# A ViT block on eight cores: class-token scores with the parts moving, raw copies in a buffer of their own, x copied ahead of wqk, and another order

## The chip, the cores and the metric

One Trainium2 chip, all 8 cores. Each core works on one batch row of its own; nothing passes between cores, and the weights are the same on all. The metric is device time in microseconds of the slowest core. TensorE (PE) does the matrix products, VectorE (DVE) and ScalarE (ACT) read its results out of PSUM, GpSimd (POOL) helps on SBUF, and SyncE (SP) issues the transfers.

## What is computed

For each batch row: a token stage, a class token put in front, one attention block with 16 heads and one block of routed experts, both with a layer norm ahead and a residual.

```python
h = einsum('bhid,oi,od->bho', x, weighted_sum, weight)   # x: (8, 512, 256, 4) -> 512 tokens of 256
h = concatenate([cls_tok, h], axis=1)                    # 513 tokens
# attention, causal, 16 heads of 16
Q, K, V = heads(ln(h) @ WQ), heads(ln(h) @ WK), heads(ln(h) @ WV)
score = einsum('bhqd,bhkd->bhqk', Q, K) / sqrt(16) + mask
score = exp(score - max(score)); score = score / sum(score)
h = h + einsum('bhqk,bhkd->bhqd', score, V) @ WO
# experts: 8 of rank 64, the two with the largest weight per token
mw = softmax(ln(h) @ router_w + router_b) * top2_mask
mixed = einsum('bser,erf->bsf', einsum('bsh,ehr->bser', ln(h), w1) * mw, w2)
h = h + gelu(mixed) @ lin2_w + lin2_b
```

## The kernel before

**Numbers in two parts.** Most products are made from fp32 values split into a high part (fp32r) and the rest: `three` (L412) multiplies high by high, high by rest and rest by high. So nearly every operand has a copy (ACT makes the high part) and a subtraction (DVE or POOL makes the rest).

**The order.** One list, `SCHEDULE`, gives the order of all steps. It is woven from streams (`STREAMS`) by a string, `WEAVE`, of one letter for each step: each letter takes the next step of its stream. Every engine walks the same list and does its own part of each step, so a place in the list is a place in the queue of PE, ACT, DVE, POOL and SP at once. Semaphores do the rest.

**The head.** SP issues, in this order, ws, the x transfers (two of 256 KB, three of 512 KB with two tiles each), the class token, wqk, wv, w1, wo and the small ones. The steps `x(k)` (ACT, L896: high part of tile k), `rest(k)` (DVE, L1100: its rest), `wtok(d)` (DVE L1090 and ACT L892) and `rest_w(d)` (DVE, L1096) prepare the eight tiles and four weight slabs. `tok(pair, k)` are 6 products for one half of the tokens (pair) with tile k; it waits for `rest(k)` and for `rest_w(k // 2)`. When a half is complete, ACT copies it to `hn` (L900), DVE and POOL normalise it (`h`, `z`), PE transposes it (`zt`, L419) and ACT and DVE split it (L870, L1049). `high(w)` and `low(w)` split the weights; `high(0)` is wqk (ACT, L875). In the old list `high(0)` stands ahead of x(5), x(6) and x(7). `h(1)` on SP starts the transfers of w2 and lw, since these lie where x was.

**Queries and keys.** `qk(j, half)` are 6 products for 128 rows of Q or K and one half of the tokens; ACT and DVE write them as two parts into `parts` (L919, L1131). `stack(i)` rearranges them by products with `pick` (L485) for the row-tiled score products; DVE writes `ks` (L1138), ACT `qs` (L913). `kblk` is the class token's key, laid out as a block for each head, in two parts.

**Class-token scores.** `cs(p)` gives each token's score with the class token's key. With the parts as weights it comes out with the tokens on the partitions: for each of two tiles of 128 tokens and each of two blocks, three products of 16 moving columns. DVE copies the result to `cs` (L1155). `shift(p, hh)` takes the maximum of it and the row maxima.

**Maxima, exponentials, values.** `max` units (L554, L558 on PE; L1174 on DVE) find the row maxima of the scores, 26 units. `shifted` transposes them and SP sends them into `qs`. `exp` units (24) make the scores again (L577) and ACT writes exponentials to `pt` (L958), in `PT_SLOTS` = 7 slots used in turn; POOL masks the diagonal ones (L841). `pv` units (L596) multiply them by the values. An exponential u that reuses a slot waits on ACT for the pv unit of u - 7. `stack`, `max` and `exp` take turns on two double PSUM banks (`scores`); nearly all other results take turns on two single banks (`general`), each use waiting for the read of the one two before.

**FFN.** Half 0 is tokens 0 to 255 with the class token, half 1 the others. `router`, `logits`, `w1` and `tt` lead to `tT`; `mid(p, f)` are 12 products, `lin(p, f)` 6. For half 0 DVE copies each `mid` result to `raw` (L1268), and ACT does the gelu from there later (L1008). `raw_a` and `raw_b` share memory with `tT`'s second half: so `tt(1, t)` waits on ACT and DVE until all eight gelus of half 0 are done. `lgT` shares memory with `mT`.

Of the kernel before, what the change touches and what calls it, by code (L numbers as in the profile page):

```python
# [49 lines left out]
PT_SLOTS = 7  # L50
# [34 lines left out]
def ffn(p):  # L85
# [16 lines left out]
    "c": [("cs", 0), ("cs", 1), ("cat",), ("cwo",), ("zc2",), ("z2c",)],  # L102
# [107 lines left out]
def build(nc, xT, cls_tok, wrow, wsT, wqk, wv, wo, rw, rb, w1, w2, lw, lb, out):  # L210
    ctx = ExitStack()
    with ctx:
        def sb(name, shape, dt=F32):
            return ctx.enter_context(nc.sbuf_tensor(name, shape, dt))
# [34 lines left out]
        _, _, raw_a, _, raw_b, tm, tT_hi, tT_lo, aT, cmp1, cmp2, wqk_in, wqk_hi, wqk_lo, wv_in, wv_hi, wv_lo, zT_hi, zT_lo = overlay(  # L249
            [("over_tm", [P, 3, NE * RK], F32), ("over_tT_hi", [P, NC, WIDE], F32), ("raw_a", [P, NC, WIDE], F32), ("over_tT_lo", [P, NC, WIDE], F32), ("raw_b", [P, NC, WIDE], F32)],  # L250
# [11 lines left out]
        lgT, outT, mT = overlay([("lgT", [2 * NE, HALF + P], F32), ("outT", [P, HT, WIDE], F32)], [("mT", [2 * HH, 2, 2, HALF], F32)])  # L262
# [5 lines left out]

        hn = sb("hn", [P, NT + 1, D])
# [6 lines left out]
        kblk_hi, kblk_lo = sb("kblk_hi", [P, HT, NH], F32R), sb("kblk_lo", [P, HT, NH], F32R)  # L276
# [12 lines left out]
        lg = sb("lg", [P, 2, 3, NE])  # L289
# [89 lines left out]
        def half_tiles(p):  # L379
            return (2 * p, 2 * p + 1)  # L380
# [25 lines left out]
        def _(pe):  # L406
# [301 lines left out]
            does = {"warm": warm_step, "pad": pad, "fill": fill, "row": row, "stack": stack, "tok": tok, "zct": zct, "zt": zt, "qk": qk, "v": v, "ckv": ckv, "cat": cat, "cs": cs_step, "cwo": cwo,  # L708
# [151 lines left out]
        def _(act):  # L860
# [169 lines left out]
            does = {"stack": stack, "consts2": consts2, "wtok": wtok_step, "x": x, "h": h, "zct": zct, "zt": zt, "qk": qk, "v": v, "ckv": ckv, "high": high,  # L1030
# [7 lines left out]
        def _(dve):  # L1038
# [219 lines left out]
            def tt(p, t):  # L1258
                i, n = (2, 2) if t == CLS else (t % 2, P)
                cols = slice(P * i, P * i + n)  # L1260
                if p == 1:
                    dve.wait_ge(g_ready, NF)
                rest_of(("tt", p, t), tT_lo[:, p, :, cols], lambda ps: ps[:, 0:NC * n].rearrange("p (c t) -> p c t", c=NC), tT_hi[:, p, :, cols])

            def mid(p, f):
                if p == 0:
                    ps, free = general.written(dve, ("mid", 0, f))
                    V.tensor_copy(raw(f), ps[:, 0:WIDE]).then_inc(free, 1)  # L1268
                    return
                rest_g(p, f)  # L1270
# [6 lines left out]
            def gelu(f):  # L1277
# [3 lines left out]
                    "h": h, "z": z_step, "zct": zct, "zt": zt, "qk": qk, "kblk": kblk, "cs": cs_step, "cwo": cwo, "zc2": zc2, "z2c": z2c,  # L1281
# [38 lines left out]
```

## Time and profile before

| | us |
|---|---|
| median of 3 runs (157.17 to 159.81) | 157.91 |
| the profiled execution | 157.43 |
| its span on the slowest core (0) | 155.6 |
| spans of the other cores | 152.3 to 155.4 |
| PE busy | 136.1 (87%) |
| DVE busy | 93.0 (60%) |
| ACT busy | 75.4 (48%) |
| POOL busy | 41.9 (27%) |

The span is the time from the first to the last instruction of a core; the execution's own time also has what lies around that. Busy times are of core 0. Matmuls are pipelined, so two that follow each other overlap in the rows: the distance of their starts is what one costs.

### The profile page before, as it was taken

Reading aid. Unit: us, or ns where it says so; the run is one execution under the profiler, and the core shown is the slowest. Engines: PE = TensorE matmul, PEld = TensorE weight load, DVE = VectorE, ACT = ScalarE, POOL = GpSimd, SP = SyncE. Lnnn points to the kernel's source line nnn. Section 1 sums busy time; section 2 is a strip of 40 time slices with the busy share of each in tenths; the row PEclk is TensorE's granted clock in tenths of the full one; section 3 lists DMA queues with packets and bytes.
Section 4 is the critical chain, followed back from the end, with each engine's and each line's share of the span. In section 5 each row is a group of like instructions: output and inputs, shape, how many; then the busy total and the mean of one; then the engine's idle time right before and its main releaser. Section 6 shows DMA issues by size and latency. Waiting matters only on the chain.

```text
span 155.6 us, 2829 instructions; the slowest of 8 cores (152.3 to 155.6 us)
## 1 busy us (share of the span) xinstructions
PE 136.1 (87%) x1073; PEld 107.0 (69%) x1073; DVE 93.0 (60%) x210; ACT 75.4 (48%) x141; POOL 41.9 (27%) x61
## 2 busy tenths in 40 slices
PE   7789397598788987888999999999999999899992
PEld 3489296597455764355556646676899799799991
DVE  4865744565668394998789848465466546322220
ACT  2860902253442618328576867876415126253342
POOL 6402001110005173645408182892020060000000
PEclk9999969789999999999999999999999999999999
DMA  5899300799000000000000000000000000020001
GB/s 87 251 299 312 99 4 0 179 267 353 11 4 0 0 4 0 6 4 0 4 4 2 0 8 0 0 6 0 0 0 4 0 0 0 4 68 0 0 6 67
DMA packets 4768, 8.00 MB, mean 51 GB/s; under 512 B 721, under 2 KB 2961, under 8 KB 4754
## 3 DMA queue, kind: packets, MB, share of 16 engines
q1 hardware_dynamic: 4752, 7.81, 17.3%
q8 instruction: 9, 0.15, 0.4%
q14 instruction: 5, 0.04, 0.1%
q10 hardware_dynamic: 2, 0.00, 0.0%
HBM read 7.22 MB, written 0.53 MB: 50 GB/s over the span
## 4 chain that ended last, share of the span: by engine, by line
PE 64%; DVE 15%; DMA 7%; ACT 5%; issue 4%; SPq 2%; POOL 0%; ACTq 0%; DVEq 0%
PE bank L412 30%; DVE top L1174 9%; PE double L412 9%; DMA wqk_in<-in_wqk 7%; PE double L577 5%; PE bank L596 4%; PE bank L419 4%; PE bank L529 3%; PE double L558 3%; ACT pt L958 3%; PE double L485 2%; PE double L554 2%; DVE tT_lo L1049 1%; DVE ks L1138 1%; SPq L721 1%
## 5 line engine op out<-in xcount | busy, mean ns | idle before, releaser
L1174 DVE TENSOR_REDUCE top<-double 128x2 f32<-128x768 f32 (+3 forms) x22 | 23.8, 1123 | 4.5 <-PE double L558 4.4
L958 ACT ACTIVATE pt<-double 128x1024 f32<-128x1024 f32 (+1 forms) x24 | 20.3, 883 | 9.9 <-PE double L577 9.8
L1275 DVE TENSOR_TENSOR g_lo<-g,g_hi 128x258 fp32r<-128x258 f32 (+1 forms) x16 | 6.7, 424 | 15.9 <-ACT g_hi L1020 14.5
L412 PE MATMUL bank<-tT_hi,w_hi 128*128 128x258 f32 (+1 forms) x48 | 14.3, 298 | 0.4 <-DVE raw_b L1268 0.3
L773 POOL TENSOR_TENSOR rstd<-veps,minus_half 128x2 f32<-128x2 f32 (+1 forms) x6 | 4.4, 734 | 37.9 <-DVE veps L1059 37.9
L412 PE MATMUL bank<-wtok_hi,x_hi 128*128 128x256 f32 x32 | 10.7, 334 | 4.3 <-DVE x_lo L1100 4.3
L841 POOL TENSOR_SCALAR_AFFINE_SELECT pt<-pt 128x512 f32<-128x512 f32 x16 | 10.1, 647 | 15.2 <-ACT pt L958 15.2
L412 PE MATMUL bank<-tT_lo,w_hi 128*128 128x258 f32 (+1 forms) x48 | 13.6, 283 | 0.0
L412 PE MATMUL bank<-tT_hi,w_lo 128*128 128x258 f32 (+1 forms) x48 | 13.5, 282 | 0.0
L793 POOL TENSOR_TENSOR w_lo<-w_raw,w_hi 128x512 fp32r<-128x512 f32 x8 | 10.1, 1274 | 7.8 <-ACT w_hi L875 7.2
L577 PE MATMUL double<-qs,ks 64*128 64x256 f32 (+1 forms) x96 | 9.7, 302 | 2.2 <-DVE top L1174 1.7
L596 PE MATMUL bank<-pt,va 128*32 128x256 f32 (+1 forms) x192 | 11.4, 350 | 0.0
L577 PEld LDWEIGHTS double<-qs,ks 64*128 64x128 f32 x96 | 6.9, 185 | 6.4 <-DVE top L1174 2.6
L412 PEld LDWEIGHTS bank<-wtok_hi,x_hi 128*128 128x128 f32 x32 | 7.6, 238 | 5.2 <-issue 5.2
L558 PE MATMUL double<-ks,qs 64*128 64x128 f32 (+3 forms) x64 | 10.9, 388 | 0.0
L412 PE MATMUL bank<-wtok_lo,x_hi 128*128 128x256 f32 x32 | 10.5, 327 | 0.0
L412 PE MATMUL bank<-wtok_hi,x_lo 128*128 128x256 f32 x32 | 10.4, 324 | 0.0
L412 PEld LDWEIGHTS bank<-tT_hi,w_hi 128*128 128x128 f32 x48 | 9.1, 189 | 1.3 <-DVE raw_b L1268 0.7
L554 PE MATMUL double<-maskq,identb 128*128 128x128 bf16 (+2 forms) x44 | 7.1, 243 | 2.4 <-DVE top L1174 1.9
L412 PEld LDWEIGHTS bank<-tT_lo,w_hi 128*128 128x128 f32 x48 | 9.1, 189 | 0.0
L412 PEld LDWEIGHTS bank<-tT_hi,w_lo 128*128 128x128 f32 x48 | 9.1, 189 | 0.0
L913 ACT ACTIVATE qs<-double 128x1024 fp32r<-128x1024 f32 x4 | 4.1, 1026 | 7.6 <-PE double L485 7.6
(192 smaller groups left out, 356.0 us busy)
## 6 DMA issues: line engine op xcount, KB each, us to landing
w_raw<-in_w SPq DMA_DIRECT2D x1, 2048.0 KB, 10.7
x_raw<-in_x SPq DMA_DIRECT2D x3, 512.0 KB, 8.0
lw_raw<-in_lw SPq DMA_DIRECT2D x1, 1024.0 KB, 14.0
x_raw<-in_x SPq DMA_DIRECT2D x2, 256.0 KB, 5.5
wqk_in<-in_wqk SPq DMA_DIRECT2D x1, 512.0 KB, 11.0
w_in<-in_w SPq DMA_DIRECT2D x1, 512.0 KB, 11.5
out_h<-outT SPq DMA_DIRECT2D x2, 129.0 KB, 2.2
ws_sb<-in_ws SPq DMA_DIRECT2D x1, 256.0 KB, 3.4
```

The costliest lines, as they stand in the source:

```text
L412: ins = T.matmul(ps, lhs(a), rhs(b), start=first and i == 0, stop=last and i == len(products) - 1, skip_group_check=True)
L419: ins = T.transpose(dst(ps), src, ident[0:n, 0:n])
L529: ins = T.matmul(ps[:, D * i:D * (i + 1)], aT[:, k, i * P:(i + 1) * P], wo_sb[:, k, :], start=(k == 0 and i == 0), stop=(k == HT - 1), ski ...
L554: T.matmul(ps[:, e, 0:w * n].rearrange("p (h n) -> p h n", h=w)[:, :, n - P:n], identb[:, :], maskq[:, :].rearrange("p (a n) -> p a n", a= ...
L558: ins = T.matmul(ps[:, e, i * n:(i + 1) * n], qs[rows_of(e), s0 + i, qt * P:(qt + 1) * P], ks[rows_of(e), s0 + i, 0:n], start=False, stop= ...
L577: ins = T.matmul(ps[:, e, i * n:(i + 1) * n], ks[rows_of(e), 2 * g + i, kt * P:(kt + 1) * P], qs[rows_of(e), 2 * g + i, q0:q0 + n], start= ...
L596: ins = T.matmul(ps[32 * j:32 * j + 32, q0:HALF], va[:, kt, 4 * g + j, :], pt[:, slot, e, i * n:(i + 1) * n], start=(kt == 0), stop=last, ...
L793: G.tensor_tensor(cut(rest), cut(loaded), cut(high).bitcast(F32), ALU.subtract).then_inc(w_part if part == 0 else w_split, 1)
L841: G.affine_select(out=tiles, in_=tiles, compare_op=ALU.is_ge, fill=0.0, base=0, pattern=[[0, 2], [0, 2], [1, P]], channel_multiplier=-1).t ...
L958: A.activation(pt[:, u % PT_SLOTS, :, 0:n], ps[:, :, 0:n], ACT.Exp, scale=DK ** -0.5).then_inc(free, 1)
L1174: V.tensor_reduce(dst, ps[:, :, 0:w * n].rearrange("p e (s n) -> p e s n", s=w), AX_X, ALU.max).then_inc(free, 1)
L1275: V.tensor_tensor(g_lo[:, slot, 0:n], g[:, slot, 0:n], g_hi[:, slot, 0:n].bitcast(F32), ALU.subtract).then_inc(g_lo_ready, 1)
```

## The change

- `cs(p)` has `kblk` as weights (both parts side by side in one tile) and the parts moving: for each block one product with 2 x 16 weight columns and 256 moving columns on the high parts, and one with 16 weight columns on the rest. The result lies the other way round, [32, 256]. ACT copies it to `csT`; a new step `cst(p)` turns it back by two transposes on PE, and DVE adds the two halves while it writes `cs`.
- `raw` is a buffer of its own. `tt(1, t)` no longer waits for the gelus of half 0. `lgT` has a place of its own too, and ACT's two waits for the transfers of `mT` in `router(0)` go.
- `pt` has 5 slots instead of 7, which makes room for `raw`.
- `WEAVE` is new throughout. x(5), x(6) and x(7) come ahead of `high(0)`; in the head the tokens' first half is finished earlier against the second; the order among `max`, `exp`, `pv` and the steps around them changes; the one `fill` product goes.

```diff
-PT_SLOTS = 7
+PT_SLOTS = 5
-    "c": [("cs", 0), ("cs", 1), ("cat",), ("cwo",), ("zc2",), ("z2c",)],
+    "c": [("cs", 0), ("cst", 0), ("cs", 1), ("cst", 1), ("cat",), ("cwo",), ("zc2",), ("z2c",)],
 WEAVE = """
-gggwgwgoxo kxkKwxrrKr xkxkKKruKk ohkxkwxkul hrxKoKKrrr lzzuzzjzjj hjzluujjcq
-qjjmlmhmql mvqhcmsmmv mmAAlDAsmc mmmahmmamA macAAaamaA saAaamaamh amcBaaaBaa
-amBaabBlmm amhcahBBbm bbbBBbsbaa bbbbaBlbBa aBBlaBlBhb bbbBBbbbaa fabbbbbabb
-bbMfbMbfMM bMfbfMfbMb Mbfffffbff fbbfffffff ffffffffff fffff
+gggxwxogxx rgxowKrxkr worrrxxkxk krrhouKkkk lukzKKKzhl uKKzzKljzj jzhljuujjc
+qhcqjjlmhm hcmqqmvsmm mAvmAlmAam amsmchlmcm acAAmhamaa aAmAsamamA ahcaamaBaa
+aaBamaBamc ammhaBBmbb BbbmbabsaB BbaBBabbaB BabblBBblb baaBBbbabb bbbbblabbf
+bbbMbMfbMb MMfbfMbffM bfMffbffbf bfbfffffff ffffffffff ffffff
 """
...
+        raw = sb("raw", [P, NF, WIDE])
-        kblk_hi, kblk_lo = sb("kblk_hi", [P, HT, NH], F32R), sb("kblk_lo", [P, HT, NH], F32R)
+        kblk, csT = sb("kblk", [P, HT, 2, NH], F32R), sb("csT", [2 * NH, 2, HALF])
...
                 ps, full = general.use(pe, ("cs", p))
-                for i, t in enumerate(half_tiles(p)):
-                    for j in range(HT):
-                        ins = three(ps[:, NH * i:NH * (i + 1)], ((0, kblk_hi), (0, kblk_lo), (1, kblk_hi)),
-                                    lambda a: parts[:, a, j, t * P:(t + 1) * P], lambda b: b[:, j, :], i == 0 and j == 0, j == HT - 1)
+                for j in range(HT):
+                    T.matmul(ps[0:2 * NH, 0:HALF], kblk[:, j, :, :].rearrange("p l h -> p (l h)"), parts[:, 0, j, HALF * p:HALF * (p + 1)],
+                             start=(j == 0), stop=(j == HT - 1))
+                for j in range(HT):
+                    ins = T.matmul(ps[0:NH, 0:HALF], kblk[:, j, 0, :], parts[:, 1, j, HALF * p:HALF * (p + 1)],
+                                   start=False, stop=(j == HT - 1), skip_group_check=True)
                 ins.then_inc(full, 1)
+
+            def cst(p):
+                general.taken(pe, ("cs", p))
+                transposes(general, ("cst", p), [
+                    (lambda ps, i=i: ps[:, 2 * NH * i:2 * NH * (i + 1)], csT[:, p, P * i:P * (i + 1)]) for i in range(2)])
...
+            def cs_step(p):
+                copy(("cs", p), csT[:, p, :], lambda ps: ps[0:2 * NH, 0:HALF])
...
-                    for hh in range(2):
-                        act.wait_ge(shift_in[0][hh], 32)
...
-                if p == 1:
-                    act.wait_ge(g_ready, NF)
...
-            def cs_step(p):
-                ps, free = general.written(dve, ("cs", p))
-                V.tensor_copy(cs[:, 2 * p:2 * p + 2, :], ps[:, 0:2 * NH].rearrange("p (t h) -> p t h", h=NH)).then_inc(free, 1)
+            def cst(p):
+                ps, free = general.written(dve, ("cst", p))
+                V.tensor_reduce(cs[:, 2 * p:2 * p + 2, :], ps[:, 0:4 * NH].rearrange("p (t l h) -> p t h l", l=2, h=NH), AX_X, ALU.add).then_inc(free, 1)
...
-                if p == 1:
-                    dve.wait_ge(g_ready, NF)
```

Read out, the two orders of the head, from the first token product on (h, z, zt: the copy, the norm and the transposes of a half):

```
before: tok00 x1 tok01 tok10 wtok2 x2 rest0 rest1 tok11 rest2 x3 tok02 x4 tok03 tok12 tok13 rest3 cls1 tok14 tok04 rest_w2 high0
        tok05 x5 tok06 wtok3 x6 tok07 zc1 low0 high1 rest4 x7 tok15 rest_w3 tok16 tok17 rest5 rest6 rest7 low1 h0 z0 zct zt0 h1 ...
after:  x0 wtok1 rest_w0 row2 x1 x2 rest0 row3 x3 rest_w1 wtok2 tok10 rest1 x4 tok00 rest2 wtok3 rest_w2 rest3 rest4 rest5 x5 x6 tok01
        x7 tok02 tok03 rest6 rest7 high0 rest_w3 cls1 tok11 tok04 tok05 tok06 low0 zc1 tok07 h0 tok12 tok13 tok14 z0 high1 low1 zct
        tok15 tok16 zt0 h1 tok17 ...
```

## Rows read from the trace of the kernel before

**Rows 1.** All cores: span, mean granted clock.

```profile
core 0: 155.6 us, clock 0.977
...
core 4: 154.8 us, clock 0.985
```

**Rows 2.** The page's 40 slices of core 0, 3.89 us each.

```profile
PE   7789397598788987888999999999999999899992
...
PEclk9999969789999999999999999999999999999999
```

**Rows 3.** The chain of waits: start, length, what.

```profile
4.40 11.03 DMA wqk_in<-in_wqk
...
16.54 1.22 DVE wqk_lo L1106
...
142.37 1.43 PE double L412 x12
```

**Rows 4.** Timeline of ACT in the head: start, length; idle before it.

```profile
6.70 1.30 ACT L896 ACTIVATE x_hi<-x_raw 128x512 fp32r<-128x512 f32 x2 [0.36 <-DMA x_raw<-in_x]
...
15.45 1.06 ACT L875 ACTIVATE wqk_hi<-wqk_in 128x1024 fp32r<-128x1024 f32 x1 [4.12 <-DMA wqk_in<-in_wqk]
...
23.87 0.60 ACT L900 ACTIVATE hn<-bank 128x512 f32<-128x512 f32 x1 [4.76 <-PE bank L412]
```

**Rows 5.** Timeline of DVE and PE in the head.

```profile
7.58 1.28 DVE L1100 TENSOR_TENSOR x_lo<-x_raw,x_hi 128x512 fp32r<-128x512 f32 x2
...
8.41 0.55 PE L412 MATMUL bank<-wtok_hi,x_hi 128*128 128x256 f32 x1 [1.76 <-DVE x_lo L1100]
...
18.52 0.39 PE L412 MATMUL bank<-wtok_hi,x_hi 128*128 128x256 f32 x1 [2.59 <-DVE x_lo L1100]
...
29.48 0.56 PE L412 MATMUL bank<-zT_hi,wqk_hi 128*128 128x256 f32 x1 [1.46 <-issue]
...
35.81 0.35 PE L412 MATMUL bank<-zT_hi,wqk_hi 128*128 128x256 f32 x1 [0.69 <-DVE zT_lo L1049]
```

**Rows 6.** The tile x_raw: its five transfers.

```profile
DMA to landing us min/median/max: 5.4/6.5/9.2
```

**Rows 7.** Timeline of PE, `cs(0)`: the first and the last of 12.

```profile
37.31 0.17 PE L412 MATMUL bank<-kblk_hi,parts 128*128 128x16 f32 x1
...
38.45 0.26 PE L412 MATMUL bank<-kblk_hi,parts 128*128 128x16 f32 x1
```

**Rows 8.** Timeline of PE and ACT: `router(1)`, `logits(1)`, a copy of 16x256.

```profile
120.70 0.40 PE L640 MATMUL bank<-z2T_hi,rw_both 128*16 128x256 f32 x2
120.94 0.39 PE L642 MATMUL bank<-z2T_lo,rw_both 128*8 128x256 f32 x2
...
123.02 0.29 PE L419 MATMUL bank<-ident,lgT 16*128 16x16 f32 x2
...
54.92 0.37 ACT L865 ACTIVATE mT<-bank 16x256 f32<-16x256 f32 x1 [0.95 <-PE bank L419]
```

**Rows 9.** Timeline of PE, `stack(1)`.

```profile
40.76 1.19 PE L485 MATMUL double<-parts,pick 64*128 64x512 f32 x8 [0.92 <-DVE ks L1138]
```

**Rows 10.** Timeline of DVE: the first maxima, and seven in a row.

```profile
44.93 3.49 DVE L1174 TENSOR_REDUCE top<-double 128x8 f32<-128x1024 f32 x3 [0.21 <-PE double L558]
...
61.88 7.48 DVE L1174 TENSOR_REDUCE top<-double 128x2 f32<-128x768 f32 x7 [1.96 <-PE double L558]
```

**Rows 11.** The page's groups: busy, mean ns; idle before, releaser.

```profile
L958 ACT ACTIVATE pt<-double 128x1024 f32<-128x1024 f32 (+1 forms) x24 | 20.3, 883 | 9.9 <-PE double L577 9.8
...
L596 PE MATMUL bank<-pt,va 128*32 128x256 f32 (+1 forms) x192 | 11.4, 350 | 0.0
```

**Rows 12.** Timeline of PE: the first product of `mid(1, 0)`.

```profile
133.84 0.36 PE L412 MATMUL double<-tT_hi,w_hi 128*128 128x256 f32 x1 [0.61 <-DVE tT_lo L1049]
```

**Rows 13.** Core 4: the first x copies on ACT, the first maximum on DVE.

```profile
7.37 1.34 ACT L896 ACTIVATE x_hi<-x_raw 128x512 fp32r<-128x512 f32 x2 [1.03 <-DMA x_raw<-in_x]
...
43.14 3.48 DVE L1174 TENSOR_REDUCE top<-double 128x8 f32<-128x1024 f32 x3 [0.20 <-PE double L558]
```

More of the change, by code:

```diff
@@ L127 @@
 WEAVE = """
-gggwgwgoxo kxkKwxrrKr xkxkKKruKk ohkxkwxkul hrxKoKKrrr lzzuzzjzjj hjzluujjcq
-qjjmlmhmql mvqhcmsmmv mmAAlDAsmc mmmahmmamA macAAaamaA saAaamaamh amcBaaaBaa
-amBaabBlmm amhcahBBbm bbbBBbsbaa bbbbaBlbBa aBBlaBlBhb bbbBBbbbaa fabbbbbabb
-bbMfbMbfMM bMfbfMfbMb Mbfffffbff fbbfffffff ffffffffff fffff
+gggwxwogxx rgxowKrxkr worrrxxkxk krrhouKkkk lukzKKKzhl uKKzzKljzj jzhljuujjc
+qhcqjjlmhm hcmqqmvsmm mAvmAlmAam amsmchlmcm acAAmhamaa aAmAsamamA ahcaamaBaa
+aaBamaBamc ammhaBBmbb BbbmbabsaB BbaBBabbaB BabblBBblb baaBBbbabb bbbbblabbf
+bbbMbMfbMb MMfbfMbffM bfMffbffbf bfbfffffff ffffffffff ffffff
 """
@@ L247, in build @@
             [("w2_hi", [P, NC, F], F32R), ("w2_lo", [P, NC, F], F32R), ("lw_hi", [P, NF, D], F32R), ("lw_lo", [P, NF, D], F32R)])
-        _, _, raw_a, _, raw_b, tm, tT_hi, tT_lo, aT, cmp1, cmp2, wqk_in, wqk_hi, wqk_lo, wv_in, wv_hi, wv_lo, zT_hi, zT_lo = overlay(
-            [("over_tm", [P, 3, NE * RK], F32), ("over_tT_hi", [P, NC, WIDE], F32), ("raw_a", [P, NC, WIDE], F32), ("over_tT_lo", [P, NC, WIDE], F32), ("raw_b", [P, NC, WIDE], F32)],
+        tm, tT_hi, tT_lo, aT, cmp1, cmp2, wqk_in, wqk_hi, wqk_lo, wv_in, wv_hi, wv_lo, zT_hi, zT_lo = overlay(
             [("tm", [P, 3, NE * RK], F32), ("tT_hi", [P, 2, NC, WIDE], F32R), ("tT_lo", [P, 2, NC, WIDE], F32R),
@@ L260, in build @@
         ws_sb, ones_row, at = overlay([("ws_sb", [P, HT, D], F32), ("ones_row", [P, P], F32)], [("at", [P, NT, D], F32)])
-        lgT, outT, mT = overlay([("lgT", [2 * NE, HALF + P], F32), ("outT", [P, HT, WIDE], F32)], [("mT", [2 * HH, 2, 2, HALF], F32)])
+        outT, mT = overlay([("outT", [P, HT, WIDE], F32)], [("mT", [2 * HH, 2, 2, HALF], F32)])
         w1_in, wtok, g, g_hi, g_lo = overlay(
@@ L288, in build @@
         minus_ones = sb("minus_ones", [P, 1])
-        lg = sb("lg", [P, 2, 3, NE])
+        lg, lgT = sb("lg", [P, 2, 3, NE]), sb("lgT", [2 * NE, HALF + P])
         lmax, lsum = sb("lmax", [P, 3]), sb("lsum", [P, 3])
@@ L387, in columns @@
             return WIDE if p == 0 else HALF
-        def raw(f):
-            return (raw_a if f < NC else raw_b)[:, f % NC, :]
         def mid_ring(p, f):
@@ L707, in _ @@
             warmed, open_group = [], []
-            does = {"warm": warm_step, "pad": pad, "fill": fill, "row": row, "stack": stack, "tok": tok, "zct": zct, "zt": zt, "qk": qk, "v": v, "ckv": ckv, "cat": cat, "cs": cs_step, "cwo": cwo,
+            does = {"warm": warm_step, "pad": pad, "fill": fill, "row": row, "stack": stack, "tok": tok, "zct": zct, "zt": zt, "qk": qk, "v": v, "ckv": ckv, "cat": cat, "cs": cs_step, "cst": cst, "cwo": cwo,
                     "z2c": z2c, "max": max_unit, "shifted": shifted, "exp": exp_unit, "pv": pv, "back": back, "att": att, "wo": wo_step,
@@ L1007, in gelu @@
                 general.taken(act, ("mid", 0, f))
-                A.activation(g[:, slot, :], raw(f), ACT.Gelu).then_inc(g_ready, 1)
+                A.activation(g[:, slot, :], raw[:, f, :], ACT.Gelu).then_inc(g_ready, 1)
                 act.wait_ge(g_ready, f + 1)
@@ L1028, in store @@
                     A.activation(outT[:, o, 0:n], ffn_sums[p][o][:, 0:n], ACT.Identity, bias=lb_sb[:, o:o + 1]).then_inc(out_ready, 1)
-            does = {"stack": stack, "consts2": consts2, "wtok": wtok_step, "x": x, "h": h, "zct": zct, "zt": zt, "qk": qk, "v": v, "ckv": ckv, "high": high,
+            does = {"stack": stack, "consts2": consts2, "wtok": wtok_step, "x": x, "h": h, "zct": zct, "zt": zt, "qk": qk, "v": v, "ckv": ckv, "cs": cs_step, "high": high,
                     "cat": cat, "z2c": z2c, "shifted": shifted, "exp": exp_unit, "sum": sum_step, "att": att, "zt2": zt2, "router": router, "logits": logits,
@@ L1138, in stack, with kblk_step @@
                 V.tensor_scalar(ks[:, PAIRS * (i // 2) + i % 2:PAIRS * (i // 2) + PAIRS:2, :], ps[:, :, :], minus_ones[:, 0:1], None, ALU.add).then_inc(free, 1)
-            def kblk():
+            def kblk_step():
                 for j in range(HT):
@@ L1145, in kblk @@
                 for j in range(HT):
-                    ins = V.tensor_scalar(kblk_hi[:, j, :], headmask[:, j, :], kc[:, j:j + 1], None, ALU.mult)
+                    ins = V.tensor_scalar(kblk[:, j, 0, :], headmask[:, j, :], kc[:, j:j + 1], None, ALU.mult)
                 step(ins)
                 for j in range(HT):
-                    ins = V.scalar_tensor_tensor(out=kblk_lo[:, j, :], in0=headmask[:, j, :], scalar=kc[:, j:j + 1],
-                                                 in1=kblk_hi[:, j, :].bitcast(F32), op0=ALU.mult, op1=ALU.subtract)
+                    ins = V.scalar_tensor_tensor(out=kblk[:, j, 1, :], in0=headmask[:, j, :], scalar=kc[:, j:j + 1],
+                                                 in1=kblk[:, j, 0, :].bitcast(F32), op0=ALU.mult, op1=ALU.subtract)
                 ins.then_inc(kblk_ready, 1)
-            def cs_step(p):
-                ps, free = general.written(dve, ("cs", p))
-                V.tensor_copy(cs[:, 2 * p:2 * p + 2, :], ps[:, 0:2 * NH].rearrange("p (t h) -> p t h", h=NH)).then_inc(free, 1)
+            def cst(p):
+                ps, free = general.written(dve, ("cst", p))
+                V.tensor_reduce(cs[:, 2 * p:2 * p + 2, :], ps[:, 0:4 * NH].rearrange("p (t l h) -> p t h l", l=2, h=NH), AX_X, ALU.add).then_inc(free, 1)
             def cwo():
@@ L1267, in mid @@
                     ps, free = general.written(dve, ("mid", 0, f))
-                    V.tensor_copy(raw(f), ps[:, 0:WIDE]).then_inc(free, 1)
+                    V.tensor_copy(raw[:, f, :], ps[:, 0:WIDE]).then_inc(free, 1)
                     return
@@ L1280, in _ @@
             does = {"stack": stack, "consts2": consts2, "cls1": cls1, "zc1": zc1, "wtok": wtok_step, "rest_w": rest_w, "rest": rest, "low": low,
-                    "h": h, "z": z_step, "zct": zct, "zt": zt, "qk": qk, "kblk": kblk, "cs": cs_step, "cwo": cwo, "zc2": zc2, "z2c": z2c,
+                    "h": h, "z": z_step, "zct": zct, "zt": zt, "qk": qk, "kblk": kblk_step, "cst": cst, "cwo": cwo, "zc2": zc2, "z2c": z2c,
                     "max": max_unit, "shift": shift, "div": div, "wo": wo_step, "z2": z2, "zt2": zt2, "logits": logits, "w1": w1_step,
```

## The prediction

> **What bounds the kernel now.** I read the cores first [rows 1]: the slowest, core 0, has a span of 155.6 us and a mean granted clock of 0.977. Then the 40 slices [rows 2]: from about 97 us (slice 25) to the end PE is at 8 to 9 tenths or more with one exception, so there only less PE work or a filled gap can help. Before that it is not full. The weakest slices lie at 16 to 20 us (a 3) and 27 to 31 us (a 5), and there or just behind the PEclk line has its only low digits (6, then 7 and 8): PE went idle, and the products that followed ran for a while at the half clock (1.2 GHz).
>
> The chain of waits says why. One single transfer is on it: wqk, issued at 4.40 and 11.03 us under way, so there at 15.43 [rows 3]. ACT's order has the copy of wqk (`high(0)`) ahead of x(5), x(6), x(7). After x(4) it waited 4.12 us for wqk, with x(5) queued behind [rows 4]. PE ran the token products (8 units of 6) from 8.41 on and then stood 2.59 us for a low part of x [rows 5]. The first half of the tokens was copied out at 23.87 [rows 4], the first product with wqk began at 29.48 and the first one of the second half at 35.81 [rows 5]. From 44.93 the row maxima (L1174) and the exponentials share two double banks, and DVE, ACT and PE wait for each other in turn [rows 9, 10]. From 108 us on PE does the FFN's products at 1.43 us for 12 [rows 3].
>
> **The head: x ahead of wqk.** The arithmetic is the same; only the places in the order change. No transfer is issued earlier, so what counts is whether x was there. SP issues in order and the x transfers stand ahead of wqk, whose issue began at 4.40; the slowest x transfer took 9.2 us [rows 6]. The last one is in by 13.6 at the latest.
>
> Now the new order from the top. x(0)'s copy ends at 6.70 + 0.64 = 7.34 [rows 4]. From there DVE has 13 operations without another waiting long: rest 0 to 7, rest_w 1 to 3 and wtok 2 and 3. Two such take 1.28 us [rows 5]; I take 0.66 each, 8.6 us together, so the last (`rest_w(3)`, which tok(0,6) needs) ends at 15.95. PE has the same number of units ahead of that, eight, from 8.2 on. In before these ran from 8.41 to 15.93 (18.52 less 2.59, [rows 5]) including the slow start, so PE is there at about the same moment. Then tok(0,6) and tok(0,7) are 12 products, 1.43 us [rows 3], with 0.3 us of latency at both ends: the first half's sum is full at 17.7 instead of 23.87, a gain of 6.2 us.
>
> From that copy to the first wqk product took 5.61 us [rows 4, 5]. Now wqk's own low part stands in DVE's way less (it is done by 18), but zt(0) stands behind more token products on PE; I take 5.9, so 23.6. wqk is there at 15.43, its split 2.3 us later, so it is no new wait. From there to qk(0,1) took 6.33 us, the first part of it at half clock. Five units of 6 products (4 qk, ckv) are 3.6 us at the full rate, the transposes of zt(1) 0.6, the wait for them 0.7: 4.9, so 28.5 instead of 35.81. The transfers of w2 and lw (SP, `h(1)`) start at the end of all tokens: before, 18 products behind 23.7, so 25.8; now 36 products and six transposes behind 17.5, about 22.8, so 3.0 us earlier; ACT's first copy of w2 comes behind the first maximum.
>
> **The class-token scores.** Before, each of the two `cs` units is 12 products of 16 columns with 128 columns of weights, from 37.31 to 38.64 (38.45 + 0.19): 1.33 us [rows 7]. After, it is 4 products with 256 moving columns and weights of 32 or 16. The trace has this shape exactly in router(1): two with 16 weight columns at 120.70, two with 8, done at 1.33 past 120, so 0.6 us [rows 8]. Added are two transposes (the like for lgT: 0.29, [rows 8]), ACT's copy of 32x256 (the like for mT: 0.37, [rows 8]) and a DVE reduction instead of a DVE copy of the same input columns, at no difference. PE: 0.9 us instead of 1.33 for each half. Each adds a wait of PE for ACT's copy. `cst(0)` stands behind stack(0), whose 8 products cover a copy of 0.37, and ahead of stack(1), where PE waited 0.92 us for DVE's ks anyway [rows 9]; `cst(1)` stands in a run of seven maxima that DVE bounds. Behind each on PE stand stack(1) and the next maxima, so if the cover were gone, ACT's 0.37 and the 0.29 would be paid, twice 0.66. So cs(0) brings 1.33 - 0.6 = 0.7 on the path: from qk(0,1) to the first maximum 44.93 - 35.81 = 9.1 becomes 8.4, and the maxima begin at 28.5 + 8.4 = 36.9, **8.0 us earlier** on core 0.
>
> The Trainium skill, "TensorE: Matmul & The Clock Gate", Part 4 (PE-mode transpose), speaks against this part: it gives some 275 ns for one transpose in a kernel, and this change adds four. The trace has two small ones in 0.29 us [rows 8]. By the page PE would save 0.2 us per half instead of 0.4, and if neither pair were hidden the forecast would be about half a us higher.
>
> **The middle, from the first maximum to the FFN.** The same 26 maxima and 24 exponentials go through the same two banks in another order, and the trace cannot show that order. What it shows: seven maxima in 7.48 us with 1.96 us of idle DVE before them [rows 10]; there the new order puts pv(0,0,0) and pv(0,0,1) (a pv unit is 11.4 / 24 = 0.48 us of PE, [rows 11]) and has one exponential fewer in front, so I take 0.9 of the 1.96. cs(1) brings 0.4. Against it stand 0.3 for the new place of `cwo` among maxima. The value: -1.0. The end on the good side: all of PE's unused time in slices 11 to 18, 16 tenths of 3.89 us, 6.2 us [rows 2]. The bad end is the exp buffers: 5 slots for 7, so exponential u waits for value product u - 5. In the old order at least five schedule steps lay between all such pairs; in the new one, five exponentials ((1,1,1), (1,2,3), (1,3,1), (1,3,2), (1,3,3)) have their value product at most 4 steps ahead, or just behind. ACT then holds up its queue (sums, tT copies) for one pv unit each: 5 x 0.48 = +2.4. I take the small value, since ACT idles 9.9 us before these operations now [rows 11].
>
> **The tail.** With raw in its own buffer tT of the second half no longer waits for the last gelu, and both tt units stand further ahead of mid(1,0). PE's wait for tT_lo there was 0.61 us [rows 12]; it goes: -0.6. Bounds 0 and -1.0 (with smaller gaps beside it). lgT in a place of its own takes two waits from ACT that had long been met: nothing.
>
> **The sum.** Core 0: 155.6 - 8.0 - 1.0 - 0.6 = 146.0. But core 0 had more slow-clock time than most, so another core will be last. Core 4 had its first x at 7.37, 0.67 later than core 0, and from its first maximum at 43.14 to its end (154.8) it needs 111.7 [rows 1, 13]. New: 36.9 + 0.67 + 111.7 - 1.6 = 147.7. The profiled execution took 157.43 for a span of 155.6, so 1.8 lies outside: **149.5 us**. The median shown is 0.5 above that execution, which I leave inside the range.
>
> **Rivals.** *The clock falls again.* A pause of about 0.8 us is left ahead of qk(0,0), with transposes around it. In before, larger ones (2.59, 1.46) were followed by the half clock; one of 0.92 at 39.8 us was not [rows 2, 5, 9]. If it falls once, some 15 products cost double, 15 x 0.12 = 1.8: 151.3. *Order and slots cost.* The middle goes to +2.4 instead of -1.0: 152.9. *A large part of the head is lost behind it*, since the maxima wait for something that did not move with the tokens (weights' transfers, POOL's low parts): only the 3.0 us by which these transfers start earlier remain: 157.4 - 3.0 = 154.4, at the edge of no change. For: POOL's low parts are tied to maxima. Against: no w2 wait shows in the chain. *The other side, slower:* five slots throttle all 19 exponentials that reuse one. The gain is 7.9; it is gone when each holds the path for 7.9 / 19 = 0.42 us, nearly a pv unit, and slower by over 2% (3.2 us more) at 0.58 us: 161. Against it: only five have so little distance.
>
> **How the numbers follow.** Forecast 0.60 (own range 147 to 151), clock 0.16, order and slots 0.13, head lost 0.07, slower 0.04. The range takes the likeliest, the clock case and order and slots up to their bound, and on the good side 3.0 of the 5.2 that the middle could still give: 146.5 to 153.2. About 2% is what a measurement of this kernel tells from no change; that border is 154.8. Below it lie the first three and a part of the fourth: faster 0.90, same 0.06, slower 0.04.
>
> **What would show it.** First hn copy on core 0 near 17.7, first qk product near 23.6, first maximum near 37, no low digits of PEclk after 15 us; cs in 4 products and 0.6 us; no wait of PE for tT_lo before mid(1,0). Wrong it would be if PE idles longer between 40 and 100 us than before, with ACT's exponentials waiting for L596, or if PEclk is low again behind the tokens.

## The result and the profile after

The kernel after takes 150.81 us (median; 150.66 to 150.91), the kernel before 157.77 in the same comparison: a ratio of 0.957 (95% interval 0.954 to 0.960), 7 us faster. The forecast was 149.5 with a range of 146.5 to 153.2. The profiled execution took 150.77 us, 1.8 of it outside the span, as before. In some executions of some kernels below several cores of a die ran at a lower granted clock (0.81 for 4 to 15 us in the profiled ones); the ratios leave out executions that this made longer, and such a core is not called clean.

The cores of the kernel after (span, mean granted clock); [rows 1] are those of before:

```profile
core 0: 146.1 us, clock 0.998
core 1: 146.5 us, clock 0.995
core 2: 148.2 us, clock 0.987
core 3: 149.0 us, clock 0.977
core 4: 145.5 us, clock 1.000
core 5: 148.7 us, clock 0.977
core 6: 146.6 us, clock 0.997
core 7: 146.8 us, clock 0.998
```

Core 0 came out at 146.1 where 146.0 was forecast. But another core is last, core 3, and by 2.9 us instead of the 1.7 that the forecast gave core 4. Its page shows where to look (40 slices of 3.73 us; [rows 2] before):

```profile
PE   6879998878979799999998989999999999999992
...
PEclk9999999996899969999999999999999999999999
```

The low digits of before, behind the tokens, are gone. There are new ones, at 33 to 41 us and at 52 to 56 us. First core 0, which has none. ACT, PE and DVE on the way to the first maximum, answering to [rows 4, 5, 7, 9, 10]:

```profile
17.45 0.60 ACT L903 ACTIVATE hn<-bank 128x512 f32<-128x512 f32 x1 [2.10 <-PE bank L408]
```

```profile
23.12 0.36 PE L408 MATMUL bank<-zT_hi,wqk_hi 128*128 128x256 f32 x1 [0.75 <-issue]
...
28.05 0.36 PE L408 MATMUL bank<-zT_hi,wqk_hi 128*128 128x256 f32 x1
...
29.55 0.39 PE L516 MATMUL bank<-parts,kblk 128*32 128x256 f32 x2
29.78 0.39 PE L519 MATMUL bank<-parts,kblk 128*16 128x256 f32 x2
30.84 1.20 PE L481 MATMUL double<-parts,pick 64*128 64x512 f32 x8 [0.67 <-DVE parts L1133]
31.97 0.30 PE L415 MATMUL bank<-ident,csT 32*128 32x32 f32 x2
32.96 1.20 PE L481 MATMUL double<-parts,pick 64*128 64x512 f32 x8 [0.68 <-DVE ks L1140]
```

```profile
30.17 0.42 DVE L1133 TENSOR_TENSOR parts<-double,parts 128x256 fp32r<-128x256 f32 x1 [0.29 <-ACT parts L922]
...
37.13 1.23 DVE L1176 TENSOR_REDUCE top<-double 128x8 f32<-128x1024 f32 x1 [0.21 <-PE double L561]
```

The head is where it was forecast: 17.45, 23.12, 28.05 and 37.13 against 17.7, 23.6, 28.5 and 36.9. One wait is new: PE stands 0.67 us ahead of `stack(0)` (L481) for the low part that DVE ends at 30.59. In before no wait is listed there; `cs(0)` filled the time until DVE's part was done (37.92 + 0.42 = 38.34):

```profile
37.92 0.42 DVE L1131 TENSOR_TENSOR parts<-double,parts 128x256 fp32r<-128x256 f32 x1 [0.29 <-ACT parts L919]
```

```profile
38.64 1.20 PE L485 MATMUL double<-parts,pick 64*128 64x512 f32 x8
```

Core 0 by stretches:

| stretch | before | after | forecast |
|---|---|---|---|
| start to first maximum | 44.93 | 37.13 | 36.9 |
| first maximum to `mid(0,0)` | 63.2 | 61.7 | 62.2 |
| `mid(0,0)` to `mid(1,0)` on PE | 25.71 | 24.96 | 25.1 |
| `mid(1,0)` to the end | 21.8 | 22.3 | 21.8 |

Part of the first row is clock. Core 0 of before ran at half clock (1.2 GHz) from 18.7 to 22.1 and from 28.9 to 32.4 us, core 0 of after nowhere. Core 1 had no such stretch in either kernel, and its first maximum came from 41.57 to 36.97: by that, an estimate, some 3 of core 0's 7.8 us are the clock that no longer fell there, and 4.6 the new order and scores.

Now core 3, whose x(4) landed late: ACT copies it at 12.39, on core 0 at 10.37.

```profile
12.39 0.63 ACT L899 ACTIVATE x_hi<-x_raw 128x512 fp32r<-128x512 f32 x1 [1.81 <-DMA x_raw<-in_x]
```

Its hn copy is at 18.38, 0.9 behind core 0's. Its first maximum is at 39.45, 2.3 behind, and its `mid(0,0)` at 102.47, 3.6 behind. The windows of both (length, then busy time and count of PE, PEld, DVE, ACT, POOL; granted clock, DMA share, GB/s); core 3:

```profile
30.00:35.00 5.00, 3.65 (x27) 2.71 (x28) 2.68 (x7) 2.97 (x5) 0.00 (x0) 0.96 0.98 295
35.00:40.00 5.00, 5.00 (x32) 3.61 (x28) 2.55 (x4) 3.15 (x6) 1.28 (x1) 0.70 0.25 83
...
45.00:50.00 5.00, 4.34 (x36) 2.97 (x36) 3.28 (x7) 2.10 (x4) 0.65 (x1) 1.00 0.01 3
50.00:55.00 5.00, 4.68 (x28) 3.70 (x26) 2.59 (x6) 1.80 (x3) 0.67 (x1) 0.67 0.00 2
```

and core 0:

```profile
30.00:35.00 5.00, 3.65 (x26) 2.42 (x24) 3.11 (x4) 3.28 (x5) 0.87 (x1) 1.00 0.98 279
35.00:40.00 5.00, 4.64 (x37) 2.91 (x36) 3.73 (x6) 3.14 (x6) 1.98 (x3) 1.00 0.20 66
...
50.00:55.00 5.00, 4.79 (x49) 2.65 (x47) 2.73 (x6) 2.42 (x5) 3.69 (x4) 1.00 0.00 0
```

Core 3 ran two stretches at the half clock, 34.6 to 38.0 us and 51.7 to 55.1 us; core 5 shows the same, core 2 one at 48.8 to 52.2 us, the other five none until their products end. The first lies behind PE's two waits in the stack stage, 1.35 of the 5 us from 30 to 35 in which PE was not busy. Core 0 has the same waits and the same 3.65 us, and its clock stayed: the rows do not show why it falls on one core and not on another. Of core 3's 2.9 us, 0.9 are its late x, 1.4 the first stretch and 1.3 the second; 0.7 came back behind `mid(0,0)`.

The groups that answer to [rows 11] (busy, mean ns; idle before):

```profile
L961 ACT ACTIVATE pt<-double 128x1024 f32<-128x1024 f32 (+1 forms) x24 | 20.5, 881 | 13.6 <-PE double L580 13.3
...
L599 PE MATMUL bank<-pt,va 128*32 128x256 f32 (+1 forms) x192 | 11.6, 351 | 0.0
```

The rows are core 3's; core 0 has 13.6 too, 13.4 of it ended by L580. ACT waits longer for scores than before (13.6 against 9.9); L599, the products that free the exponential slots, can have ended 0.3 us of that at most, since the scores of L580 ended 13.3.

### The profile page after: what moved, and what is told of

It is laid out like the page before. It is cut to its first block, busy times and chain, and to the rows that moved or that the text cites. A ratio compares the mean times of both kernels' runs of the same rounds, so it can differ in the third digit from the quotient of the medians.

```text
span 149.0 us, 2806 instructions; the slowest of 8 cores (145.5 to 149.0 us)
## 1 busy us (share of the span) xinstructions
PE 136.1 (91%) x1061; PEld 105.8 (71%) x1061; DVE 91.7 (61%) x210; ACT 76.9 (52%) x143; POOL 42.5 (29%) x61
## 4 chain that ended last, share of the span: by engine, by line
PE 71%; DVE 15%; DMA 5%; ACT 2%; issue 2%; SPq 1%; POOL 0%; ACTq 0%; DVEq 0%
PE bank L408 35%; PE double L408 10%; DVE top L1176 10%; PE bank L599 5%; PE bank L415 5%; PE double L580 5%; DMA x_raw<-in_x 4%; PE double L561 3%; PE double L481 3%; PE bank L532 2%; PE double L557 2%; DVE ks L1140 2%; DMA qs<-mT 1%; ACT pt L961 1%; DVE raw L1268 1%
## 5 line engine op out<-in xcount | busy, mean ns | idle before, releaser
L961 ACT ACTIVATE pt<-double 128x1024 f32<-128x1024 f32 (+1 forms) x24 | 20.5, 881 | 13.6 <-PE double L580 13.3
L599 PE MATMUL bank<-pt,va 128*32 128x256 f32 (+1 forms) x192 | 11.6, 351 | 0.0
L580 PE MATMUL double<-qs,ks 64*128 64x256 f32 (+1 forms) x96 | 10.2, 312 | 1.3 <-DVE top L1176 0.8
L580 PEld LDWEIGHTS double<-qs,ks 64*128 64x128 f32 x96 | 7.0, 190 | 5.6 <-issue 2.8
L481 PE MATMUL double<-parts,pick 64*128 64x512 f32 x32 | 5.7, 461 | 2.4 <-DVE ks L1140 1.1
## 6 DMA issues: line engine op xcount, KB each, us to landing
lw_raw<-in_lw SPq DMA_DIRECT2D x1, 1024.0 KB, 13.4
```

The costliest lines, as they stand in the source:

```text
L481: ins = T.matmul(ps[:, u, :], pick[rows_of(u), which, b, :], parts[rows_of(u), part, tile, :], start=(part == 0), stop=(part == 1))
L580: ins = T.matmul(ps[:, e, i * n:(i + 1) * n], ks[rows_of(e), 2 * g + i, kt * P:(kt + 1) * P], qs[rows_of(e), 2 * g + i, q0:q0 + n], start= ...
L599: ins = T.matmul(ps[32 * j:32 * j + 32, q0:HALF], va[:, kt, 4 * g + j, :], pt[:, slot, e, i * n:(i + 1) * n], start=(kt == 0), stop=last, ...
L961: A.activation(pt[:, u % PT_SLOTS, :, 0:n], ps[:, :, 0:n], ACT.Exp, scale=DK ** -0.5).then_inc(free, 1)
```

## The experiments

Landmarks are read per core. "Clean" is a core whose granted clock shows no drop in the stretch that is read. Of the head the median over the eight cores of the first hn copy is given: before 22.0, after 17.5.

**x first, undone and alone.** In the kernel after, wqk's copy goes back ahead of x(5):

```diff
+move(('high', 0), after=('rest', 5))
```

> The changed kernel with one step moved back: ACT copies wqk ahead of x(5), x(6), x(7) again. Theory (most of the gain is that these x copies no longer stand behind the wait for wqk): the first half of the tokens is full about 4 us later again, near 21.5 us, PE pauses over 2 us ahead of that, and the time is 154 to 157 us. Rival (the gain comes from the rest of the new order): 150 to 152 us.

Measured: 153.66 us, ratio 0.978 (0.972 to 0.984). The hn copy is at 21.8 and the first maxima lie at 40.4 to 43.7: before, they lay at 41.6 to 44.9, after at 36.6 to 39.5. Most of the head's gain is lost, but only about 3 us of the time. The half clock sits elsewhere: six of eight cores have it once from 17 to 25 us, and of all only one has it later. The time just missed the theory's 154 to 157. On core 6, without half clock, the first maximum is at 40.38, 3.3 later than on core 0 of the kernel after; the six with half clock in the head have it at 41.3 to 43.7.

The same step alone, in the kernel before:

```diff
+move(('high', 0), after=('x', 7))
+move(('high', 1), after=('high', 0))
+move(('low', 0), after=('rest', 7))
```

> The kernel before with its order changed in one point alone: the copies of wqk and wv come after x(7), and DVE's low part of wqk after rest(7). Theory: the first half of the tokens is full near 18 us instead of 23.9, and the time is 151 to 153.5 us. Rival (without the rest of the new order the x copies are hidden behind something else): over 156 us.

Measured: ratio 0.989 (0.986 to 0.993), 1.7 us, hn copy at 20.5. The theory missed: a wait took the place of the one removed. DVE (first fence) and ACT (second) on core 2:

```profile
11.98 0.43 DVE L1065 BATCH_NORM_STATS2 stats<-hn 128x6 f32<-128x256 f32 x1 [1.40 <-DMA hn<-in_cls_tok]
...
13.33 0.68 DVE L1101 TENSOR_TENSOR wtok<-double,ws_sb 128x512 f32<-128x512 f32 x1
```

```profile
14.05 0.63 ACT L903 ACTIVATE wtok_hi<-wtok 128x512 fp32r<-128x512 f32 x1 [2.24 <-DVE wtok L1101]
14.59 1.14 ACT L907 ACTIVATE x_hi<-x_raw 128x512 fp32r<-128x512 f32 x2
```

DVE waits for the class token's transfer; `wtok(3)` is queued behind it, ACT's copy of wtok behind that, and x(6) and x(7) behind the copy. The kernel after has `cls1` behind all x. So that was moved too, with wv's copy and low part behind z(0) (the moves of wqk's two steps stay):

```diff
...
+move(('high', 1), after=('z', 0))
+move(('low', 1), after=('z', 0))
...
+move(('cls1',), after=('rest', 7))
+move(('zc1',), after=('low', 0))
```

> The kernel before with its old class-token scores, old buffers (seven exponential slots) and old order from the first key products on; in the head the wqk copy goes behind x(7), the class token's own steps behind rest(7), and the copy of the value weights behind z(0). Theory (the head's gain is made by two moves together, x ahead of wqk and the class token out of the way): first hn copy at 17.3 to 18.3 us on core 0, first maximum at 36.8 to 37.8 (45 before), 152.5 to 155 us with what the cores lose to the half clock. Rival (the head needs the rest of the new order too, as the run with x alone lets one think): hn copy at 19.5 or later, 155 to 157 us.

Measured: ratio 0.976 (0.967 to 0.985), hn copy still at 20.4. The rival held for the head; the two times in the ratio, 154.1 and 154.3, lie in the theory's range. Three cores have a half-clock stretch behind their hn copy, where the run with x first alone has six. The head's waits are gone: the only one listed on PE from 5 us to the copy is the first, and core 0's copy came at

```profile
20.27 0.60 ACT L914 ACTIVATE hn<-bank 128x512 f32<-128x512 f32 x1 [5.04 <-PE bank L426]
```

PE itself is now the limit: thirteen units of six products stand ahead of the end of the first half's sum, ten in the kernel after. So the second half's units went back too:

```diff
+move(('tok', 1, 4), after=('h', 0))   # and (1, 3), (1, 2)
+move(('tok', 1, 7), after=('z', 0))   # and (1, 6), (1, 5)
```

> The kernel of the run with x and the class token (old scores of the class token, old buffers, old order behind the head), and in its head six of the second half's token units moved too: tok(1,2) to tok(1,4) behind tok(0,7) and h(0), tok(1,5) to tok(1,7) behind z(0), as in the kernel after. There PE was busy from 8.4 us on without a pause, with 13 units ahead of the end of the first half's sum against 10 in the kernel after. Theory (PE's own order is the rest of the head's gain): three units of 0.72 less, first hn copy at 17.3 to 18.6, first maximum at 36.8 to 38.0 on cores without half clock there, undisturbed cores 148.5 to 149.5, time 152 to 154. Rival (something else of the new head is needed): hn at 19.4 or later, 154 to 155.5.

Measured: hn copy at 17.6 (17.2 to 18.5), as in the kernel after, so the theory holds for the head. Core 4, clean, has its first maximum at 38.03 and a span of 148.6. The time, 154.69 us against 157.78, is not used; cores 0 to 3 have a granted clock of 0.81 from 17 to 33 us. In this order of the moves 4.4 us of the head came as 1.5 for x first, 0.1 for the class token and 2.8 for PE's order; and with that order but wqk's copy ahead of x(5) it was 21.8, in the first experiment. PE's order alone in the kernel before was not tried.

**The class token's scores, alone and undone.** In the kernel before, with cst behind `stack(0)` and behind max (0,4,4):

```diff
-    ins = three(ps[:, NH * i:NH * (i + 1)], ((0, kblk_hi), (0, kblk_lo), (1, kblk_hi)), ...)
+    T.matmul(ps[0:2 * NH, 0:HALF], kblk[:, j, :, :]..., parts[:, 0, j, ...], ...)
+    T.matmul(ps[0:NH, 0:HALF], kblk[:, j, 0, :], parts[:, 1, j, ...], ...)
```

> The kernel before with the new class-token scores alone (parts moving, turned back by PE), their second step behind stack(0) and behind the maximum (0,4,4). The prediction's step: 0.7 us of it reach the path ahead of the maxima and 0.4 the middle, 156.4 to 157.0 against 157.6. What the kernel after showed: stack(0) waits for the low parts of the half's q and k anyway, so products saved ahead of it bring 0 to 0.3 us there: 157.3 to 157.9. Rival against both: the added transposes, at the 0.275 us each that one page states, lie open and it gets slower, 158 or more.

Measured: ratio 1.002 (0.998 to 1.006). Nothing, as the second theory had it: from qk(0,1) to the first maximum 9.08 us on core 3, before 9.12; from there to `mid(0,0)` 63.2, before 63.2. Core 3's PE:

```profile
34.85 0.40 PE L530 MATMUL bank<-parts,kblk 128*32 128x256 f32 x2
35.08 0.40 PE L533 MATMUL bank<-parts,kblk 128*16 128x256 f32 x2
36.14 1.20 PE L495 MATMUL double<-parts,pick 64*128 64x512 f32 x8 [0.66 <-DVE parts L1151]
```

The 0.7 us saved are PE's wait now. Then the kernel after with the old scores:

```diff
-SCHEDULE = schedule()
+SCHEDULE = [s for s in schedule() if s[0] != "cst"]
...   # and cs of before
```

> The kernel after with the class token's scores as before (parts as weights, 12 products for each half, no copy and no turning back); order, head and buffers are those of after. Prediction's step: the new form brings 0.7 on the way to the first maximum and 0.4 in the middle, so without it 151.9. Theory now (both halves' saving goes into waits for DVE's low parts and maxima): from qk(0,1) to the first maximum 9.1 to 9.4 as with the new form, from the first maximum to mid(0,0) 61.7 to 62.1 on undisturbed cores, 150.4 to 151.2 us. Rival: the longer products keep PE busier where its clock fell, so the half clock at 34 to 38 us goes and it gets faster, 149.2 to 150.2.

Measured: 153.60, ratio 0.978 (0.971 to 0.984), 2.9 us slower than the kernel after; all three missed the time. On core 5, clean, the path ahead of the first maximum is as expected (28.81 to 37.95, 9.14), and the middle takes 62.3 instead of 61.7. Behind cs(1)'s twelve products stands the next wait for a maximum, 0.85 us, where the kernel after has 0.32 and 0.31. PE of core 5:

```profile
38.62 0.28 PE L408 MATMUL bank<-kblk_hi,parts 128*128 128x16 f32 x1
...
39.87 0.26 PE L408 MATMUL bank<-kblk_hi,parts 128*128 128x16 f32 x1
...
42.13 0.73 PE L481 MATMUL double<-parts,pick 64*128 64x512 f32 x4 [0.85 <-DVE top L1166]
```

So 0.6 of the 2.9 are path. The clock fell more, not less. The slowest core, 1, also has a granted clock of 0.81 from 19 to 34 us; without such cores the slowest is core 6 with 151.2, 2.2 more than core 3 of the kernel after. Core 6's windows:

```profile
40.00:45.00 5.00, 4.53 (x20) 2.21 (x20) 3.06 (x3) 1.02 (x1) 2.27 (x2) 0.50 0.00 0
45.00:50.00 5.00, 5.00 (x28) 3.57 (x24) 1.16 (x5) 2.09 (x4) 0.41 (x1) 0.54 0.00 0
```

Core 6 ran at half clock from 39 to 49 us and again from 53 to 56, core 7 from 45 to 48; between 39 and 48 us no core of the kernel after does. Whether the products with 16 moving columns or the longer wait behind them set it off was not separated.

**The order of the middle and the slots.** The kernel after with its head, scores, buffers and five slots, but the old order from the first maximum on:

```diff
...   # HEAD: the new order up to the first max; WEAVE: the old one
+SCHEDULE = HEAD + [s for s in schedule() if s not in HEAD and s != ("fill",)]
+SCHEDULE.insert(SCHEDULE.index(("max", 2, 3, 1)) + 1, ("cst", 1))
```

> The changed kernel (its buffers, its class-token scores, 5 slots) with the new order up to the first maximum and the order of the kernel before from there on. Theory (the new order of maxima, exponentials and values brings 1 to 2 us): 152 to 153 us. Rival one (with 5 slots the old order, made for 7, stalls): over 154 us. Rival two (the order of the middle brings nothing): 150.8 us.

Measured: ratio 0.978 (0.971 to 0.984), from times of 152.9 to 154.4. On clean cores (1 and 7) the middle takes 63.3 us: as much as before with seven slots (63.2), and 1.6 more than with the new order. So the new order brings what the middle gained, the theory's 1 to 2 us, and five slots cost nothing that can be seen. The time lies mostly above the theory's 152 to 153, since the slowest cores lose more at half clock as well (core 0 from 57 to 67 us).

**The tail.** The kernel with eleven dummy products (below), with the waits for the last gelu and gelu(7)'s old place put back (in the new order gelu(7) stands behind `tt` on ACT, where the wait would never end):

```diff
+if p == 1:
+    act.wait_ge(g_ready, NF)     # and on DVE
...
+SCHEDULE.remove(('gelu', 7))
+SCHEDULE.insert(SCHEDULE.index(('gelu', 6)) + 1, ('gelu', 7))
```

> The kernel with eleven dummy products (149.0 us, no half clock) with the waits of before put back: the copies of tT of the second half wait for the last gelu on ACT and DVE, and gelu(7) stands ahead of them in the order. Theory (the own buffer for the raw copies removes PE's wait ahead of mid(1,0), which was 0.2 of the way from mid(0,0) to the end on core 0 of the kernel after): the wait for tT_lo is back at 0.3 to 0.7 us, 149.2 to 149.6. Prediction's size: +0.6, 149.6. Rival (PE has other work to bridge it, and the own buffer pays nothing): 148.8 to 149.1.

Measured: 150.62, against 149.01 without. Cores 0 to 3 have a granted clock of 0.81 from 17 to 32 us, so a later stretch is read: from `mid(0,0)` to `mid(1,0)` 25.8 to 25.9 us on all cores against 24.9, +0.9. The sign is the theory's, the size above its 0.3 to 0.7. The wait itself on core 4 (first fence); and on core 1 of the run with the old middle, which has the own buffer and no wait for gelu but the old order (second):

```profile
124.68 0.36 PE L416 MATMUL double<-tT_hi,w_hi 128*128 128x256 f32 x1 [1.05 <-DVE tT_lo L1067]
```

```profile
126.12 0.36 PE L418 MATMUL double<-tT_hi,w_hi 128*128 128x256 f32 x1 [0.55 <-DVE tT_lo L1061]
```

With the new order but these waits and gelu(7)'s place it is 1.05, with the buffer alone 0.55, before it was 0.61 [rows 12], and with both none is listed. The tail's gain needs both: in the old order gelu(7) stands ahead of `tt` in ACT's queue anyway.

**PE kept busy.** The theory for core 3 is that PE's short waits let the clock fall. A step of dummy products into a bank that no one reads was put into them:

```diff
+def busy(n):
+    pe.wait_ge(h_ready, 2)
+    for _ in range(n):
+        T.matmul(bank[2][:, :], warm[:, :], zeros(4), start=True, stop=True)
```

First seventeen, in eight places:

> The changed kernel with 17 products of zeros put into PE's waits between cs(0) and exp(0,0,0), written to a bank that is free there; nothing reads them. Theory (the slowest cores lose 2 to 3 us since PE's pauses there are followed by stretches at the half clock): no low granted clock between 30 and 56 us on any core, slowest span 146.5 to 147.5, time 148.3 to 149.3 us. Rival (the slowest cores are late for another cause, such as a late x transfer): slowest span and time as in the changed kernel, 150.8, or later by up to 1 us for the added products.

Measured: 149.34, ratio 0.952 (0.948 to 0.956), no half clock on any core from 15 us to the end of its products, slowest span 147.5. The theory held. Then eleven in five places, six in two, and the kernel after again beside the eleven:

> The kernel after with eleven dummy products of 512 columns instead of the seventeen of the run before, where PE waits for DVE: three behind cs(0), three behind cst(0), two behind max(1,0,2), one behind stack(2), two behind max(1,4,2). Theory (a few products in the longest waits are enough to keep the full clock): no half clock from 15 us on on any core, slowest span at 147.5 or less, 148.8 to 149.5 us; the middle on an undisturbed core at 62.0 instead of the 62.35 with seventeen. Rival (the stretch behind stack(2) and (3) needs all of them): a half-clock stretch at 49 to 55 us is back on some cores, 149.8 to 150.8.

> The kernel after with six dummy products alone, three behind cs(0) and three behind cst(0), in PE's two waits of 0.67 and 0.68 us in the stack stage; those among the maxima are left out. Theory (a half-clock stretch follows the waits just ahead of it, so each place needs its own cover): no half clock at 34 to 38 us on any core, the stretch at 48 to 55 us still there on some, 149.3 to 150.5 us. Rival (one cover early is enough, as the second stretch is a consequence of the first): no half clock at all from 33 us on, 148.5 to 149.1 us.

> The kernel after unchanged, so that it stands beside the one with dummy products on the same chip: 150.5 to 151.1 us, half clock at 34 to 38 or 48 to 55 us on the slowest cores.

Measured: eleven give 149.01 (148.81 to 149.57), ratio 0.944 (0.939 to 0.949); the kernel after on the same chip 150.73 (149.57 to 151.29), 0.954 (0.948 to 0.960). The slowest execution with eleven is as fast as the fastest without. Eleven show no half clock on any core until its products end, and the middle takes 61.9 instead of 61.7. Core 3 with eleven:

```profile
30.00:35.00 5.00, 4.99 (x35) 2.95 (x33) 2.69 (x7) 3.02 (x5) 0.00 (x0) 1.00 0.95 291
...
50.00:55.00 5.00, 4.79 (x48) 3.20 (x48) 2.55 (x7) 3.14 (x4) 2.44 (x3) 1.00 0.00 0
```

Its slowest core is at 147.2 though its x is as late as core 3's was (hn copy at 18.34). Six, all in the stack stage, give 149.2 (0.946, 0.940 to 0.952). No core has the first stretch; three have the second at 49 to 53 us, one at 42 to 46. But this second trace of the kernel after has no first stretch either, only the second on five cores. So the mean granted clocks of all executions are read: cores with two stretches have 0.977, with one 0.987 or 0.988. In seven of ten executions of the kernel after one to four cores have 0.977, with six products none in any of six. With six, 0.988 stands on one to four cores each time; with eleven or seventeen no core has it. So six take the first stretch away and leave the second, and each place needs its own cover. The kernel with eleven products is the fastest here; it is not told from the six or the seventeen by these intervals.

## Why the prediction came out as it did

- **The head** (forecast 8.0 on core 0, measured 7.8) came as worked out: the same DVE and PE counts, and no wait for wqk. What the steps did not split off is the clock, some 3 us of it (a core without half clock gains 4.6); nor did they say that x ahead of wqk alone moves the hn copy by only 1.5 of 4.4; PE's order of the two halves' units carries more.
- **cs(0)'s 0.7 on the path: wrong.** The cost was right (0.62 against 0.6 forecast), the cover was not looked for: `stack(0)` reads low parts that DVE ends at 30.59, so PE waits 0.67 us. The trace of before held it: cs was there the work that hid DVE's part. That the first maximum still came near the forecast is two errors that cancel, 0.5 gained by qk(0,1) and 0.7 missed.
- **cs(1)'s 0.4 and cwo's 0.3 within the middle's -1.0:** it was -1.5. Undoing the scores in the kernel after costs 0.6 in the middle on a clean core, so the new order has about 0.9 by itself; in the old order the new scores bring 0.0. The sign was right, the term mis-sized. The bad bound, five slots, did not show.
- **The transposes:** 0.30 us for two, as the row on lgT gave [rows 8]; each lasts 0.22 to 0.24 us, and they overlap. The Trainium skill, "TensorE: Matmul & The Clock Gate", Part 4 (PE-mode transpose), gives about 275 ns for one of 128x128. The trace agrees for one (those of 128x128 on hn last 0.27 us here), but two in a row do not cost twice that, as the estimate by the page had it; the trace's 0.30 stands.
- **The tail** (-0.6): -0.75 on PE, but on core 0 the end took 0.5 more, all of it behind the start of PE's last product (3.3 us to the end before, 3.8 after), where the last output transfer lands. Its cause was told half: the buffer without the new order leaves 0.55 of the wait.
- **"Another core will be last", 147.7: the step that failed.** It was sized by core 4's late x alone. What made the last core is a late x and two half-clock stretches, 149.0. The rival "the clock falls again" had the mechanism, its price (1.8 for one fall, measured 1.4 and 1.3) and nearly its time (151.3 against 150.8), but put the fall ahead of qk(0,0), where none came, and was given 0.16. It counted one fall of 1.8 on top of core 4's late x; two falls, less the 0.7 that came back, are near that partly by luck. The likeliest case, a clock that stays, held for five cores of eight; the time is that of the slowest. With eleven dummy products, and so with the clock kept, the slowest core has 147.2 and the time is 149.0, against the forecast's 147.7 and 149.5.
- **Core 0's 146.1 against 146.0 is partly luck too:** against the forecast the head was 0.2 longer, the middle 0.5 shorter, the way to `mid(1,0)` 0.1 shorter and the end 0.5 longer.
- **The other rivals:** the head was not lost behind it, order and slots did not cost, and the slots did not make it slower.

## What to carry to other kernels

Before a saving on PE is put on the path, ask what the next product on PE reads and when that is ready: here 1.3 us of products in front of `stack(0)` became 0.6, and nothing behind them came earlier. When the time is that of the slowest of eight cores, a stretch with short waits on PE costs as soon as one core drops its clock behind them, so clean and slowest cores are two forecasts. Parts of such a change do not add: alone in the kernel before, x first brought 1.7 us and the scores nothing, but undoing x first, the scores or the order in the finished kernel cost about 3 us each.

## What was not expected of the hardware

- Waits of 0.67 and 0.68 us, with 1.2 us of products between them, were followed by the half clock on two cores of eight in one execution (not on core 0, with the same waits) and on none in another of the same program. The Trainium skill, "TensorE: Matmul & The Clock Gate", section "A second HAM failure mode: psum-queue depth-cycling", tells of a kernel whose clock goes up and down because PE idles briefly between groups of products; core 3's windows agree (0.96, 0.70, 1.00, 0.67), and filling the waits ended it.
- Eleven dummy products took 1.7 us off the time (150.73 to 149.01) at a cost of 0.2 us on a clean core.
- With products of 16 moving columns instead of 256, and the longer wait behind them, the clock fell elsewhere and for longer (core 6: 39 to 49 us). On that core this cost more than the 0.6 us of path: its middle takes 67.0 us, against 62.3 on clean cores.
- The last output transfer differs between cores: from the start of PE's last product to the end of the span core 3 took 3.2 us and core 2 5.1 in the same execution.
